# Sorting the edges of a graph attention layer in two sets, the second set's steps inside the rounds of the first

### What does this kernel compute?

```python
messages = x[col]
gate = messages @ W_gate.T + b_gate
h = messages @ W_lin.T + b_lin
g = gate[:, 0]
seg_max = jax.ops.segment_max(g, row, num_segments=n)
e = jnp.exp(g - seg_max[row])
denom = jax.ops.segment_sum(e, row, num_segments=n) + 1e-16
attn = (e / denom[row])[:, None]
pooled = jax.ops.segment_sum(attn * h, row, num_segments=n)
x = _layernorm(x + pooled @ W_out.T + b_out, axis=-1)
```

### What was edited?

The edges are split into two sets of 639 tiles and of 1,022 (the last not full). Each is sorted by itself, with 17 levels over 5 and over 8 blocks of 128 x 128 keys. The first set is sorted ahead of the rounds. Of the second set's steps, 64 stand ahead of round 0, and the others are dealt out over rounds 0 to 12, those of a round in one run in front of its softmax. There are 19 rounds for the first set and 28 for the second, 47 in all, with the same 42 chunks. A chunk is prepared two rounds ahead, in the middle of a round's batches, and no longer one round ahead at the start of the round. The sums of the first set, with its running maxima in a further column, are stored in HBM and cleared; at the end the sums of both sets are scaled to a common maximum and mixed. The table of nodes is built between the turnings of the first sort.

```diff
-LOG_COLS, LOG_ROWS = 8, 7
-BIG = 7
+LOG_COLS, LOG_ROWS = 7, 7
...
+SETS = 2
+BIG = (5, 8)
+PARTS = (((0, 2), (2, 5)), ((0, 4), (4, 8)))
+JOINT = (2, 4)
+LAGS = (4, 2)
...
+SET_TILES = (639, 1022)
...
+SORT_ROUNDS = 13
+SORT_AHEAD = 64
+FILL = 2
+SPILLS = ((0, 40), (40, 80), (80, BLOCKS))
...
+def prepared_in(r):
+    if r + 2 < FIRST_CHUNK[1] + 2:
+        return r + 2
+    h, n = set_of_round(r)
+    c = FIRST_CHUNK[h] + n + 2
+    return c if h == 1 and c < CHUNKS else None
...
+def sort_orders():
+    short = [(1, g) + step for step in kinds(0, ("short", len(SHORT))) for g in range(2)]
+    ahead = [(0, g) + step for step in kinds(0, ("short", len(SHORT))) for g in range(2)]
+    for steps in stretches(0):
+        ahead += steps + short[:FILL]
+        short = short[FILL:]
+    late = short + [step for steps in stretches(1) for step in steps]
+    return ahead, late
+
+
+def sort_slice(late, r):
+    if r >= SORT_ROUNDS:
+        return []
+    left = len(late) - SORT_AHEAD
+    return late[SORT_AHEAD + r * left // SORT_ROUNDS:SORT_AHEAD + (r + 1) * left // SORT_ROUNDS]
+
+
...
+        tail_loads = ((("kept", 0), ("kept", 1), ("kept", 2), ("kept", 3), ("x", 3)),
+                      (("kept", 4), ("x", 4), ("kept", 5), ("x", 5), ("kept", 6)),
+                      (("x", 6), ("kept", 7), ("x", 7), ("kept", 8), ("x", 8)),
...
+            store_keys(0, 0)
+            sp.wait_ge(keys_stored, 48)
+            sp.wait_ge(part_stored[0][0], 16)
             load_chunk(0)
-            store_keys(1)
-            sp.wait_ge(part_stored[1], 16)
-            for g in range(len(x_sort)):
-                load_x(g)
-            for c in range(1, CHUNKS):
-                sp.wait_ge(k3_used, c)
+            load_chunk(1)
+            store_keys(0, 1)
+            sp.wait_ge(part_stored[0][1], 16)
+            for g in range(3):
+                load_x(g, tail_in[0])
+            for c in range(2, FIRST_CHUNK[1]):
                 load_chunk(c)
-            for g in range(len(x_sort), GROUPS):
-                sp.wait_ge(tiles_summed, last_use(x_ring[g - len(x_sort)][0]))
-                load_x(g)
+            for g in range(2):
+                store_keys(1, g)
+            for g in range(2):
+                sp.wait_ge(part_stored[1][g], 16)
+            for c in range(FIRST_CHUNK[1], FIRST_CHUNK[1] + 4):
+                load_chunk(c)
+
+            for n, (lo, hi) in enumerate(SPILLS):
+                sp.wait_ge(sums_added, slots_upto(SET_CHUNKS[0] + n + 1) + 2 * BATCH)
...
+            turn_prep(0, 0)
+            sum_ended(0)
             choose_rows(0)
-            for n in range(ROUNDS):
-                if n + 1 < ROUNDS:
-                    turn_prep(n + 1)
-                if n < CHUNKS:
-                    turn_softmax(n)
-                choose_drops(n)
-                if n + 1 < ROUNDS:
-                    choose_rows(n + 1)
-                sum_slots(n)
+            turn_prep(1, 0)
+            for step in turnings(late_order[:SORT_AHEAD]):
+                turn(*step)
+            for r in range(ROUNDS):
+                if r + 1 < ROUNDS:
...
+            for n, step in enumerate(first_order):
+                if n == 8:
+                    build_keys(1)
+                sort_step(*step)
+            assert done[0] == [all_steps, all_steps]
+            prepare(0, 0)
             find_ended(0)
-            for step in last_rows[1:]:
-                sort_step(1, *step)
-            assert done == [all_steps, all_steps]
...
+
             find_places(0)
             at = {}
             for b in range(2):
                 spread_batch(0, b, at)
-            for n in range(ROUNDS):
-                end = batches_of(n)
-                if n + 1 < CHUNKS:
-                    prepare(n + 1)
-                if n + 1 < ROUNDS:
-                    find_ended(n + 1)
-                if n < CHUNKS:
-                    softmax(n)
-                if n + 1 < ROUNDS:
-                    place_slots(n + 1)
-                if n < CHUNKS:
-                    dve.wait_ge(weights_ready, n + 1)
-                dve.wait_ge(drops_ready, n + 1)
-                for b in range(2, end):
-                    spread_batch(n, b, at, (n, b - 2))
-                    if b == PLACES_AT and n + 1 < ROUNDS:
-                        find_places(n + 1)
+            for step in late_order[:SORT_AHEAD]:
+                sort_step(*step)
+            for r in range(ROUNDS):
+                end = batches_of(r)
+                if r + 1 < ROUNDS:
+                    find_ended(r + 1)
+                for step in sort_slice(late_order, r):
+                    sort_step(*step)
+                if chunk_of(r) is not None:
+                    softmax(chunk_of(r))
+                if r + 1 < ROUNDS:
+                    place_slots(r + 1)
+                if chunk_of(r) is not None:
+                    dve.wait_ge(weights_ready, chunk_of(r) + 1)
+                dve.wait_ge(drops_ready, r + 1)
+                if 0 <= r - FIRST_ROUND[1] < len(SPILLS):
+                    dve.wait_ge(sums_zeroed, r - FIRST_ROUND[1] + 1)
+                for b in range(2, max(end, PLACES_AT + 1)):
+                    if b < end:
+                        spread_batch(r, b, at, (r, b - 2))
+                    if b == PLACES_AT and r + 1 < ROUNDS:
+                        find_places(r + 1)
+                    if b == PLACES_AT and prepared_in(r) is not None:
+                        prepare(prepared_in(r), r + 2)
                 for b in range(2):
-                    if n + 1 < ROUNDS:
-                        spread_batch(n + 1, b, at, (n, end - 2 + b))
+                    if r + 1 < ROUNDS:
+                        spread_batch(r + 1, b, at, (r, end - 2 + b))
                     else:
-                        add_batch(n, end - 2 + b, at)
+                        add_batch(r, end - 2 + b, at)
+                if 0 <= r - SET_CHUNKS[0] < len(SPILLS):
+                    keep_columns(r - SET_CHUNKS[0])
+            assert done[1] == [all_steps, all_steps]
...
+            def mix_x(g):
+                for load in (x_load[g], kept_load[g]):
+                    dve.wait_ge(tail_in[load], 16 * loads_in[load])
+                for c in range(GB):
+                    block = g * GB + c
+                    ins = dve.scalar_tensor_tensor(x_at[g][:, c, :], kept_at[g][:, c, 1:WIDTH], kept_scale[:, block:block + 1],
+                                                   x_at[g][:, c, :], ALU.mult, ALU.add)
+                ins.then_inc(x_mixed, 1)
 ```

More of the change, by code:

```diff
@@ L94, in batches_of @@
-def batches_of(n):
-    return -(-min(T, SLOTS - n * T) // BATCH)
-def last_use(c):
[L99 to L108, removed]
+    assert NODE_ROWS * NODE_COLS == NODES and EDGES % P and sum(P * m + r for m, r in zip(MAIN_COLS, REST_ROWS)) == EDGES
+    assert (WINDOW - 1) * T >= BLOCKS - 1 and NODES < BLOCKS * P and RING == WINDOW + 1
@@ new lines, in check_shapes, with set_of_round, chunk_of, set_of_chunk @@
+    assert BLOCKS % GB == 0 and GROUPS % 2 == 0 and all(batches_of(r) % 2 == 0 for r in range(ROUNDS))
+def set_of_round(r):
+    h = int(r >= FIRST_ROUND[1])
+    return h, r - FIRST_ROUND[h]
+def chunk_of(r):
+    h, n = set_of_round(r)
+    return FIRST_CHUNK[h] + n if n < SET_CHUNKS[h] else None
+def set_of_chunk(c):
+    h = int(c >= FIRST_CHUNK[1])
+    return h, c - FIRST_CHUNK[h]
+def prepared_in(r):
+    if r + 2 < FIRST_CHUNK[1] + 2:
+        return r + 2
+    h, n = set_of_round(r)
+    c = FIRST_CHUNK[h] + n + 2
+    return c if h == 1 and c < CHUNKS else None
@@ new lines, in prepared_upto, with chunks_upto, batches_of, batches_upto @@
+def prepared_upto(r):
+    return 2 + sum(prepared_in(q) is not None for q in range(r))
+def chunks_upto(r):
+    return sum(chunk_of(q) is not None for q in range(r))
+def tiles_of(c):
+    h, n = set_of_chunk(c)
+    return min(T, SET_TILES[h] - n * T)
+def batches_of(r):
+    h, n = set_of_round(r)
+    return -(-min(T, SET_SLOTS[h] - n * T) // BATCH)
+def batches_upto(r):
+    return sum(batches_of(q) for q in range(r))
+def slots_upto(r):
+    return batches_upto(r) * BATCH
+def last_use(c):
+    h, n = set_of_chunk(c)
+    slot = min(n * T + T - 1 + BLOCKS - 1, SET_SLOTS[h] - 1)
+    return batches_upto(FIRST_ROUND[h] + slot // T) + (slot % T) // BATCH + 1
@@ new lines, in steps_before, with by_turns @@
+def steps_before():
+    to_cols, to_rows = {}, {}
+    steps = len(SHORT)
+    for k in range(LOG_COLS, LOG_KEYS + 1):
+        steps += 1 + max(0, k - LOG_BIG)
+        to_cols[k] = steps
+        steps += min(k - LOG_COLS, LOG_ROWS)
+        to_rows[k] = steps
+        steps += LOG_COLS
+    return to_cols, to_rows, steps
+def by_turns(h, steps, lag):
+    order = []
+    for n in range(len(steps) + lag):
+        if n < len(steps):
+            order.append((h, 0) + steps[n])
+        if n >= lag:
+            order.append((h, 1) + steps[n - lag])
+    return order
@@ new lines, in kinds, with stretches, turned @@
```

(64 more changed lines are left out.)

697 lines of the change are left out of this document (399 added, 298 removed).

### What does the profiler show before the change?

How to read it: one execution, slowest core, us unless ns; L and a number is a source line. 1 busy time by engine, 2 the same in 40 slices (tenths; PEclk the granted TensorE clock), 3 DMA queues, 4 the chain that set the end, 5 groups by cost and what they waited for, 6 DMA issues and landing times.

```text
span 3900.0 us, 26980 instructions
## 1 busy us (share of the span) xinstructions
PE 1194.3 (31%) x5447; PEld 1045.4 (27%) x5447; DVE 1597.4 (41%) x5936; ACT 690.5 (18%) x2101; POOL 1648.6 (42%) x1715
## 2 busy tenths in 40 slices
PE   6221122233223332233222332233322332223352
PEld 4111122233222222232222322222222322223351
DVE  9999422343223322243223432233222432234357
ACT  3111021112111121111211121111211112111214
POOL 1100545435553455434554355534554345543505
PEclk8555555555555555555555555555555555555565
DMA  2000211111111111111111111111111111111122
GB/s 117 35 0 0 65 35 38 32 29 37 38 38 29 32 38 37 34 29 34 38 38 31 29 37 38 37 28 31 37 37 36 28 33 39 38 32 29 36 54 66
DMA packets 88552, 143.50 MB, mean 37 GB/s; under 512 B 28850, under 2 KB 60189, under 8 KB 88271
## 3 DMA queue, kind: packets, MB, share of 16 engines
q0 software_dynamic: 53152, 110.66, 12.7%
q1 hardware_dynamic: 34512, 30.91, 2.4%
q10 hardware_dynamic: 732, 0.20, 0.0%
HBM read 127.84 MB, written 13.83 MB: 36 GB/s over the span
## 4 chain that ended last, share of the span: by engine, by line
another core or an unknown queue 38%; DVE 28%; issue 18%; PE 10%; DVEq 4%; POOL 2%; ACT 0%; DMA 0%; SPq 0%; ACTq 0%; POOLq 0%
DVE nodes_sb L939 11%; PE bank L640 6%; DVE spread L934 3%; PE bank L586 2%; DVE rows_a L781 2%; POOL ring L405 1%; DVE rows_b L781 1%; DVE rows_a L780 1%; DVE rows_b L780 1%; DVEq L943 1%; DVEq L928 1%; DVE turn_b L781 1%; PE bank L620 1%; DVE turn_b L780 1%
## 5 line engine op out<-in xcount | busy, mean ns | idle before, releaser
L405 POOL DMA_INDIRECT ring<-node_table,gather_at x1661 | 1574.2, 948 | 2005.1 <-ACTq L469 1511.2
L640 PE MATMUL bank<-ring,spread 128*128 x3520 | 771.6, 398 | 1899.1 <-issue 865.8
L934 DVE TENSOR_SCALAR spread<-iota_row,places 128x128 f32<-128x128 f32 x1760 | 497.5, 283 | 2032.9 <-remote 1557.6
L640 PEld LDWEIGHTS bank<-ring,spread 128*128 128x128 f32 x3520 | 691.6, 297 | 1974.4 <-issue 1973.5
L484 ACT ACTIVATE ring<-ring,weights 128x129 f32<-128x129 f32 x1664 | 549.0, 393 | 392.0 <-issue 392.0
L939 DVE SCALAR_TENSOR_TENSOR nodes_sb<-nodes_sb,drops,bank 128x129 f32 x1760 | 612.2, 348 | 3.9 <-issue 1.6
L467 ACT ACTIVATE gather_at<-bank 128x40 int32<-128x40 f32 x42 | 8.6, 204 | 1972.7 <-PE bank L580 1947.9
L620 PE MATMUL bank<-chosen,drop_x 40*128 40x40 f32 x352 | 82.6, 407 | 16.2 <-issue 15.4
L586 PE MATMUL bank<-ended,ones 40*128 40x40 f32 x352 | 83.5, 410 | 8.3 <-DVE ended L732 6.1
L610 PE MATMUL bank<-chosen,row_f 40*128 40x40 f32 x352 | 83.8, 411 | 6.4 <-DVEq L747 6.4
L579 PE MATMUL bank<-ident,dst_f 40*128 40x40 f32 x42 | 12.5, 297 | 238.1 <-DVEq L724 223.6
(11 more groups left out here) (150 smaller groups left out, 1045.4 us busy)
## 6 DMA issues: line engine op xcount, KB each, us to landing
ring<-node_table,gather_at POOLq DMA_INDIRECT x1661
node_table<-ring SPq DMA_DIRECT2D x1, 6347.7 KB
nodes_sb<-in_x SPq DMA_DIRECT2D x10, 625.0 KB
ring<-in_x SPq DMA_DIRECT2D x9, 448.0 KB, 5.3
out<-ring SPq DMA_DIRECT2D x9, 448.0 KB
k<-sorted_keys SPq DMA_DIRECT2D x126, 20.0 KB
rows_a<-in_x SPq DMA_DIRECT2D x2, 448.0 KB
rows_b<-in_x SPq DMA_DIRECT2D x2, 448.0 KB
```

What stands on the lines that cost most here:

```text
L405: pool.indirect_dma_start(out=chunk_rows[c % RING][:, t, :], out_offset=None, in_=table[:, :], in_offset=bass.IndirectOffsetOnAxis(ap=gath ...
L640: last = pe.matmul(tile_ps(slot), lhsT=spread[:, slot, :], rhs=ring[:, bass.ds(got[slot], WIDTH)], start=True, stop=True)
L934: return dve.tensor_scalar(spread[:, slot, :], iota_row[:, :], places[n % 2][:, t:t + 1], None, ALU.is_equal)
```

### How fast was the old version?

| what | value |
| --- | --- |
| time, median of 3 runs | 3897.46 us (3894.18 to 3898.76) |
| the profiled execution's own time | 3901.78 us |
| its span | 3900.0 us |
| busy: PE, DVE, ACT, POOL | 1194.3, 1597.4, 690.5, 1648.6 us |
| share of the chain that ended last: another core or an unknown queue | 38% |
| the same: DVE; issue; PE | 28%; 18%; 10% |
| mean granted TensorE clock | 0.558 of full speed |

### What was expected?

The prediction took the repeated round of 40 gathers, holding VectorE, to set the time. It summed 3897 - 200 + 25 + 180 + 84 - 50 + 34 + 24 = 3,994, and said 3,990 us, range 3,420 to 4,130.

### What happened to the run time?

New time over old: 1.0105, so slower.

The changed kernel takes 3939.37 us, the median of 6 runs (3935.77 to 3942.59), and the kernel before 3898.64 us beside it (3894.18 to 3901.24). The ratio is 1.0105, with a 95% interval of 1.0092 to 1.0118: 1% slower, where 2.4% slower had been forecast. The profiled execution of the changed kernel has a span of 3945.5 us, 45.5 us over that of before.

A forecast was written before the change was run, and what follows sets the result against it.

The forecast's parts named there:

- The round stays at 80 us: Repeated round of 40 gathers: sets the time at 78.4 us a round, about 45 us idle on VectorE while gathers fly.
- The other side: Rounds: the hold belongs to the spreads, so a round takes 65 us, near 3,350 us in all; chance of faster 0.42.
- VectorE being held up by the gathers, wherever it stands in its program: Rounds: gathers in flight hold VectorE whatever it runs; about 45 us a round look idle.
- some 10 us: Rounds: VectorE work that gets through beside the gathers in flight, some 10 us.
- Sorting in the rounds: Second set's sorting steps in 13 rounds: 14 us each, nearly all in the open, 180 us added.
- The start: Before the rounds: first gather at 220 us instead of 421.55 saves 200; 64 steps ahead add 25 not hidden.
- Three rounds without gathers: Added rounds: 84 us more, of which 50 come back because two chunks are gathered early.
- The mixing at the end: End of kernel: 98 mixing operations at 348 ns add 34 us.
- small work in each round: All 47 rounds: 0.5 us more small work in each, 24 us.

### Why was the prediction wrong?

**The main cause of the measured outcome.** A round is 40 gathers, 48.8 us; then 6 us until the softmax may start; then 25 us of softmax, batches and preparation of the next chunk, which nothing hides: 80 us. While the gathers are in flight VectorE waits for most of the time, above all for signals of TensorE: the first scan of the softmax began 6.8 to 14.5 us after TensorE had turned its input, and 0.04 us after it where the last gather had been issued 10 us or more before. Preparing a chunk half a round earlier put other work beside the gathers, 12 us of VectorE's instead of 5.5, but the scan was now held until the gathers were over, and the softmax and its exchanges with TensorE and ScalarE came to stand behind them. A round stayed at 79.9 us (80.3 before). With no gain in the rounds, the change is a sum of small terms, read from the scans of the softmax: the start -120, sorting inside the rounds +91, three more rounds +80, the end of the rounds -36, the tail +41, the rest -10; 45.5 us in the profiled executions. That gathers set the hold was shown by leaving out every second one: a round fell from 80 to 58.0 us, with all other work unchanged.

**The round stays at 80 us: right, for a reason only half right.** The prediction held that about 45 us a round are lost while gathers are in flight, wherever the program stands, and that moving the gathers would not shorten the round. The stops are indeed at other places now, two batches (of four slots each) and the scan instead of two batches, 41 us in the round shown and 47 before. That the 31 us behind the last gather came out alike is in part luck, as other work stands in them: before, a release after 7.4 us and then nine batches; now, a release after 6.2 us, the softmax, a wait of 6 us and the batches up to the preparation. The other side, a round of 65 us, needed the hold to belong to the spreads (VectorE's 0/1 matrices), and only 8 us from the release to the next preparation; the scan, and a copy of ScalarE, were held just as long, and the 8 us were 25.

**"VectorE being held up by the gathers, wherever it stands in its program": this step failed.** VectorE's work is not held; what it waits for is, and its drains. A single VectorE instruction of 12.9 us put in front of the softmax of 29 rounds left a round at 80.3 us. Forty short operations of 0.34 us in the same place, about as much work, cost 9 us a round when they drained every four, and 6 to 7 us when pairs waited for VectorE's own semaphore. Beside the gathers three such drains took 2 to 4 us and five such waits 1.3 to 2 us, but the ones right behind a long stop took nothing. How much of this belongs to draining and waiting, and how much to issuing many short instructions, is not settled: forty short operations with neither were not run, and ScalarE's short activations, which wait for nothing, fell from one in 0.29 us to one in 1.1 to 1.4 us beside the gathers. Why the gathers do any of this stays open. The "some 10 us" of work that the prediction saw pass beside the gathers before were 5.5 us.

**Sorting in the rounds, 14 us each and "nearly all in the open", 180 us: the term that was mis-sized.** It measured 91.3 us over the twelve rounds from chunk 0 to 12, 7.6 us each. With all sorting ahead of round 0, the first softmax came 145.9 us later, those rounds took 80.0 us each, and the kernel took 3995.89 us instead of 3939.37. So the steps of a round were 12 us of work in the open and not 14, and inside the rounds 4 of these 12 were hidden beside the gathers. The term was 89 us too large; the errors of the others took back part of it, and left 92 us forecast against 41 measured.

**The start: 200 saved, 25 given back, forecast -175; measured -120.** The first gather started at 233.4 us, not at 220, which is 188 saved. From it to the first softmax 120.6 us pass, and 52.9 before: 68 given back, not 25. Two chunks are gathered there in one go of 102 us (100 us before), and now the 64 steps and the sorting run of round 0 stand beside them and ahead of the first softmax; they wait for each other and for the turnings, and are slowed. The run of round 0 is one of the thirteen that the prediction counted with the sorting, so up to 14 of these 55 us belong to that term. By luck the 55 us made up for over half of the 89 us by which the sorting term was too large.

**The smaller terms.** Three rounds without gathers, 84 less 50 forecast: 80 less 36 measured. The mixing at the end, 34 forecast: the tail grew by 41. Windows of the changed kernel's tail and of the one before:

```profile
3749.00:3945.00 196.00, 57.66 (x292) 52.15 (x292) 151.64 (x596) 51.93 (x145) 52.41 (x28) 0.60 0.27 80
```

```profile
3744.00:3900.00 156.00, 59.04 (x293) 53.52 (x292) 105.81 (x484) 51.31 (x142) 52.07 (x28) 0.61 0.19 56
```

(Window, its length, busy us of PE, its weight loads, DVE, ACT and POOL with counts, granted TensorE clock, DMA share, GB/s.) VectorE has 46 us more work there and the other engines have the same, so the tail was VectorE's. The 24 us for small work in each round, put at 0.5 us a round, did not show: rounds without sorting are 0.4 us shorter than before. Forecast and measured sums: -175 + 180 + 34 + 34 + 24 = 97, and -120 + 91 + 44 + 41 - 10 = 46.

### What carries over to other kernels?

Where GpSimd gathers in bursts, measure what a signal costs inside a burst and outside, for each pair of engines. Here TensorE's signal to VectorE's scan took 0.04 us outside and 6.8 to 14.5 us inside, VectorE's to TensorE 0.14 us inside, and no engine was busy for half of the span. Put beside the burst long instructions that wait for nobody, and keep outside it what waits for TensorE, chains of dependent steps, drains and long rows of short activations. Before moving the burst against the rest of the round, add up what then stands behind its end: here the softmax took the place of the batches, and the round stayed at 80 us.

### What did the hardware show?

- Beside gathers TensorE's signals arrived late. In the round shown of the changed kernel, VectorE went on 9.6, 24 and 14.4 us after the end of the matmuls it waited for, and in the kernel before 25 and 42 us after; ScalarE copied a turned block 8.7 us after it was ready (425.5, 434.20). VectorE's own stops ahead of these instructions were 9 to 19 us, and 32.6 us in the kernel before.
- A signal from VectorE to TensorE passed in 0.14 us at the same time.
- VectorE's semaphore to itself took 1.3 to 2 us and a drain 2 to 4 us in the middle and at the end of a stretch of work beside gathers, and nothing in its first 3 us. Short operations in a row kept their 0.34 to 0.36 us, and an instruction of 12.94 us its length.
- ScalarE's activations of 0.40 us, which wait for nothing, followed each other after 0.29 us in the first 15 us of a burst and after 1.1 to 1.4 us from 20 us on.
- None of this was seen in the first 9 us of a burst, and it ended 5 to 8 us behind the issue of its last gather.
- VectorE can hold GpSimd too. While ten minimum and maximum operations with two inputs in SBUF followed each other without a gap, one gather took 3.61 us instead of 0.95, until VectorE paused; beside the one long reduction, with one input, gathers kept their 1.25 us. The Trainium skill, "SBUF — State Buffer", section "Who interferes with whom", has a VectorE operation with two SBUF inputs contend with a GpSimd instruction that reads SBUF, and a tensor_reduce never. The trace agrees on both. The same section infers that a tensor_tensor does not stop the making of descriptors; here the issue of a gather was stopped by it for 2.7 us, and the measurement decides. The bursts beside the sorting took 49.5 to 52.3 us instead of 48.8, which this may explain; it explains none of the long holds of VectorE, during which it runs nothing.
